# Fourier mode products with images innermost in every layer, chunked spectra loads and four weight buffers

## What was changed

In layers 1 to 3 the spectra no longer go straight into `b_d`. They come in chunks of 32 images and four steps (1024 KB) into the two halves of `x_part`, and VectorE and ScalarE each copy one half of a chunk into `b_d`, the images innermost, as layer 0 has them. A chunk is loaded when the chunk before the last is copied, and a copy stands behind the evacuation of each step. There are four weight buffers in place of two, one new and one in `stats_ax`, in all layers. In layers 1 to 3 the first two weight pairs are loaded at the start of the forward stage and the first two chunks near its end. The semaphores `z_ev` and `z_ea` count single copies now. The matmuls, the evacuations and the stores keep their shapes.

```diff
@@ -167,7 +167,8 @@
 
     def of(self, turn, buf):
 
-        return self.sems[buf], turn * (8 * self.dmas) + (self.credit + 16 * self.dmas - 8 * self.dmas * buf)
+        share = 16 * self.dmas // len(self.sems)
+        return self.sems[buf], turn * share + (self.credit + 16 * self.dmas - share * buf)
 
 
 def build(nc, B, ins, consts, out, spectra, products, field, x_spectra):
@@ -264,6 +265,9 @@
         halved = sb("halved", [128, 2])
         zero = sb("zero", [128, 1])
 
+        b_w_early = sb("b_w_early", [128, 4096])
+        b_w = [b_w_early[:, :], stats_ax[:, 0:4096], bw0, bw1]
+
         ps = ctx.enter_context(nc.psum_tensor("ps", [128, 8, BANK], F32))
 
 
@@ -290,9 +294,9 @@
         a_st = dma_sem("a_st", 1, 32)
 
         b_ld = dma_sem("b_ld", 1, 0)
-        b_wl = dma_sem("b_wl", 2, 0)
+        b_wl = dma_sem("b_wl", 2, 0, bufs=4)
         b_wn = sem("b_wn", 2, 0)
-        b_mm = sem("b_mm", 4, 20, "tensor")
+        b_mm = sem("b_mm", 4, 28, "tensor")
         b_ea = sem("b_ea", 2, 4, "scalar")
         b_ev = sem("b_ev", 2, 4, "vector")
         b_st = dma_sem("b_st", 1, 16)
@@ -455,14 +459,43 @@
             x_pairs = ins["x"].rearrange("(q b) c n -> q (b c) n", b=2)
             x_quarters = x_spectra.rearrange("k r i (g b) m -> k g (r i) (b m)", g=4)
 
+            chunks = spectra.rearrange("k p (q b) m -> k q p (b m)", q=4)
+
             def load_x(k, buf):
                 for g in range(4):
                     sp.dma_start(x_part[32 * g:32 * g + 8, 2048 * buf:2048 * buf + 2048], x_quarters[k, g]).then_inc(z_x.sems[buf], 16)
 
             def one(layer, func):
                 base = layer * NP
+                xbase = layer * NX
+
+                def load_w(k, buf):
+
+                    sp.wait_ge(*b_mm.at(xbase + 2 * k - 7))
+                    sp.sem_inc(sp_turns, 1)
+                    wv = b_w[buf].rearrange("p (x r n) -> p x r n", x=2, r=2)
+                    sp.dma_start(wv[0:64, :, 0], w_pairs["wr"][layer, k]).then_inc(b_wl.sems[buf], 16)
+                    sp.dma_start(wv[0:64, :, 1], w_pairs["wi"][layer, k]).then_inc(b_wl.sems[buf], 16)
+
+                def load_chunk(k, q):
+                    g = 4 * k + q
+                    for copied in (z_ev, z_ea):
+                        sp.wait_ge(*copied.at(xbase + g - 2))
+                        sp.sem_inc(sp_turns, 1)
+                    buf = q % 2
+                    sp.dma_start(x_part[:, 2048 * buf:2048 * buf + 2048], chunks[k, q]).then_inc(b_ld.sems[buf], 16)
+
+                def stored_by(p):
+                    for b in range(2):
+                        sp.wait_ge(*a_st.of((layer - 1) * NP + p - 1 + b, b))
+                        sp.sem_inc(sp_turns, 1)
+
                 if func is ACT.Gelu:
                     first = a_base(layer)
+                    sp.wait_ge(*n_dve.at(layer))
+                    sp.sem_inc(sp_turns, 1)
+                    load_w(0, 0)
+                    load_w(1, 1)
 
 
                     def a_load(p, buf):
@@ -481,50 +514,41 @@
                     with sp.Fori(0, NP // 2 - 2) as j:
                         a_slot(2 * j + 1, 1, True)
                         a_slot(2 * j + 2, 0, True)
+                    stored_by(NP // 2 - 1)
+                    load_chunk(0, 0)
+                    load_chunk(0, 1)
                     a_slot(NP - 3, 1, True)
                     a_slot(NP - 2, 0, False)
                     a_slot(NP - 1, 1, False)
                     a_slot(NP, 0, False)
 
-                xbase = layer * NX
-                def load_w(k, buf):
-
-                    sp.wait_ge(*b_mm.at(xbase + 2 * k - 3))
-                    sp.sem_inc(sp_turns, 1)
-                    wv = b_w[buf].rearrange("p (x r n) -> p x r n", x=2, r=2)
-                    sp.dma_start(wv[0:64, :, 0], w_pairs["wr"][layer, k]).then_inc(b_wl.sems[buf], 16)
-                    sp.dma_start(wv[0:64, :, 1], w_pairs["wi"][layer, k]).then_inc(b_wl.sems[buf], 16)
-                def load_d(k, buf):
-
-                    sp.wait_ge(*b_mm.at(xbase + 4 * k - 5))
-                    sp.sem_inc(sp_turns, 1)
-                    sp.dma_start(b_d[buf], spectra[k].rearrange("p b m -> p (b m)")).then_inc(b_ld.sems[buf], 16)
                 def store(x, buf):
                     sp.wait_ge(*b_ea.at(xbase + x))
                     sp.sem_inc(sp_turns, 1)
                     sp.wait_ge(*b_ev.at(xbase + x))
                     sp.sem_inc(sp_turns, 1)
                     sp.dma_start(prod_w[x], b_o[buf][0:B, :].rearrange("p (g n) -> p g n", g=2)).then_inc(b_st.sems[buf], 16)
-                load_w(0, 0)
                 if func is ACT.Gelu:
-                    for buf in range(2):
-                        sp.wait_ge(*a_st.of((layer - 1) * NP + NP - 2 + buf, buf))
-                        sp.sem_inc(sp_turns, 1)
-                    load_d(0, 0)
+                    load_w(2, 2)
+                    load_w(3, 3)
+                    stored_by(3 * NP // 4 - 1)
+                    load_chunk(0, 2)
+                    stored_by(NP - 1)
+                    load_chunk(0, 3)
+                    load_chunk(1, 0)
+                    load_chunk(1, 1)
                 else:
-                    load_x(0, 0)
-                load_w(1, 1)
-                if func is ACT.Gelu:
-                    load_d(1, 1)
-                else:
-                    load_x(1, 1)
+                    for k in range(4):
+                        load_w(k, k)
+                        if k < 2:
+                            load_x(k, k)
                 with sp.Fori(0, NX // 8 - 1) as j:
                     for v in range(8):
                         store(8 * j + v, v % 2)
                         if v % 2 == 1:
-                            load_w(4 * j + v // 2 + 2, v // 2 % 2)
-                        if v % 4 == 3 and func is ACT.Gelu:
-                            load_d(2 * j + v // 4 + 2, v // 4)
+                            load_w(4 * j + v // 2 + 4, v // 2)
+                        if func is ACT.Gelu:
+                            load_chunk(2 * j + (v + 6) // 4, (v + 2) % 4)
                         elif v % 4 == 3:
                             for g in range(4):
                                 sp.wait_ge(*z_mm[g].at(2 * j + v // 4))
@@ -532,8 +556,8 @@
                             load_x(2 * j + v // 4 + 2, v // 4)
                 for v in range(8):
                     store(NX - 8 + v, v % 2)
-                    if v in (1, 3):
-                        load_w(NX // 2 - 2 + v // 2, v // 2 % 2)
+                    if v < 2 and func is ACT.Gelu:
+                        load_chunk(NX // 4 - 1, v + 2)
 
                 for b in range(2):
                     sp.wait_ge(*c_om.at(base - 1))
@@ -639,11 +663,11 @@
             pool.memset(fc0x[:, :], 0.0).then_inc(s_zero.sem, 1)
             pool.memset(x_part, 0.0).then_inc(s_zero.sem, 1)
             def one(layer, func):
-                with pool.Fori(0, NX // 4) as j:
-                    for v in range(4):
+                with pool.Fori(0, NX // 8) as j:
+                    for v in range(8):
                         wv = b_w[v // 2].rearrange("p (x r n) -> p x r n", x=2, r=2)[:, v % 2]
                         if v % 2 == 0:
-                            pool.wait_ge(*b_wl.of(layer * (NX // 2) + 2 * j + v // 2, v // 2))
+                            pool.wait_ge(*b_wl.of(layer * (NX // 2) + 4 * j + v // 2, v // 2))
 
                         none = zero[0:64, 0:1].to_broadcast([64, M2 * C])
                         pool.tensor_tensor(wv[64:128, 0], none, wv[0:64, 1], ALU.subtract).then_inc(b_wn.sem, 1)
@@ -721,11 +745,11 @@
                 def step_x(j, v, more):
                     x = 8 * j + v
                     if v % 4 == 0:
-                        pe.wait_ge(*z_ev.at(2 * j + v // 4))
-                        pe.wait_ge(*z_ea.at(2 * j + v // 4))
+                        pe.wait_ge(*z_ev.at(x + 3))
+                        pe.wait_ge(*z_ea.at(x + 3))
                     pe.wait_ge(*b_wn.at(x))
                     dv = b_d[v // 4].rearrange("p (y x b) -> p x y b", b=B, y=M2)
-                    wv = b_w[v // 2 % 2].rearrange("p (x r y o) -> p x y r o", x=2, r=2, o=C)[:, v % 2]
+                    wv = b_w[v // 2].rearrange("p (x r y o) -> p x y r o", x=2, r=2, o=C)[:, v % 2]
                     for n in range(4):
                         pe.wait_ge(*(b_ev if n % 2 == 0 else b_ea).at(x - 1, n // 2 + 1))
                         for i in range(4):
@@ -746,10 +770,11 @@
                     for v in range(8):
                         x = 8 * j + v
                         if v % 4 == 0:
-                            pe.wait_ge(*b_ld.of((layer - 1) * (NX // 4) + 2 * j + v // 4, v // 4))
+                            pe.wait_ge(*z_ev.at(xbase + x + 3))
+                            pe.wait_ge(*z_ea.at(xbase + x + 3))
                         pe.wait_ge(*b_wn.at(xbase + x))
-                        dv = b_d[v // 4].rearrange("p (b y x) -> p x y b", b=B, y=M2)
```

(57 more changed lines are left out.)

## The computation

```python
M1, M2, WIDTH, LAYERS = (16, 16, 64, 4)
def _spectral_conv(h, w1, w2):
    xf = jnp.fft.rfft2(h)
    top = jnp.einsum('bixy,ioxy->boxy', xf[:, :, :M1, :M2], w1)
    bot = jnp.einsum('bixy,ioxy->boxy', xf[:, :, -M1:, :M2], w2)
    of = jnp.zeros(xf.shape, dtype=xf.dtype)
    of = of.at[:, :, :M1, :M2].set(top)
    of = of.at[:, :, -M1:, :M2].set(bot)
    return jnp.fft.irfft2(of, s=(h.shape[-2], h.shape[-1]))
h = einsum('bhwi,ic->bhwc', x, fc0_w) + fc0_b          # 3 -> 64 channels, then channels first
for l in range(LAYERS):
    sc = _spectral_conv(h, w1r[l] + 1j * w1i[l], w2r[l] + 1j * w2i[l])
    pw = einsum('bihw,oi->bohw', h, pw_w[l]) + pw_b[l][None, :, None, None]
    y = sc + pw
    y = (y - mean(y)) * rsqrt(var(y) + EPS)            # over images, rows and columns
    h = gelu(y * gamma[l] + beta[l])
h = gelu(h @ fc1_w + fc1_b) @ fc2_w + fc2_b            # then the attention and expert blocks, once
```

## Where the time went without the edit

| | |
|---|---|
| median of the timed runs | 7788.44 us |
| profiled execution, own time | 7806.27 us |
| its span | 7804.4 us |
| busy in the span: PE, PEld, DVE, ACT, POOL | 82%, 53%, 62%, 55%, 6% |
| DMA over the span | 261 GB/s, 16 engines' share 72.3% |
| mode products of layer 1 in the span | about 1562 to 1832 us |
| mode products of layer 0 | about 93 to 329 us |
| transfers of one layer 1 to 3, mode products | spectra in 8 x 4096 KB; weights in 2 x 16 x 512 KB; products out 32 x 1024 KB |

### Its profile

How to read it: one execution, slowest core, us unless ns; L and a number is a source line. 1 busy time by engine, 2 the same in 40 slices (tenths; PEclk the granted TensorE clock), 3 DMA queues, 4 the chain that set the end, 5 groups by cost and what they waited for, 6 DMA issues and landing times.

```text
span 7804.4 us, 327025 instructions
## 1 busy us (share of the span) xinstructions
PE 6405.6 (82%) x142381; PEld 4104.4 (53%) x142381; DVE 4871.4 (62%) x6972; ACT 4294.0 (55%) x4353; POOL 488.9 (6%) x271
## 2 busy tenths in 40 slices
PE   6799968888888788788888688888887999976766
PEld 4677733386666433586666333866664333334444
DVE  3377789914777799517777899147775222235555
ACT  2366655514777555216776555147776888853323
POOL 3300000041000000230000000410000000000000
PEclk8899999989999899999999999899999999988888
DMA  6677789898999899889999898989996333320000
GB/s 184 187 274 272 276 287 314 290 322 303 378 381 385 310 313 313 293 305 362 376 377 379 285 312 286 329 314 378 377 384 259 145 140 140 142 79 4 4 4 4
DMA packets 473101, 2042.36 MB, mean 262 GB/s; under 512 B 63568, under 2 KB 261072, under 8 KB 378832
## 3 DMA queue, kind: packets, MB, share of 16 engines
q1 hardware_dynamic: 472912, 2039.60, 72.3%
HBM read 1261.45 MB, written 775.95 MB: 261 GB/s over the span
## 4 chain that ended last, share of the span: by engine, by line
issue 65%; PE 19%; POOL 5%; DMA 5%; ACT 4%; DVE 2%; ACTq 0%; SPq 0%; POOLq 0%; DVEq 0%
PE ps L859 5%; DMA arena<-field 4%; POOL arena L650 3%; POOL arena L649 2%; PE ps L781 2%; PE ps L868 2%; ACT arena L1272 2%; ACT arena L1366 2%; PE ps L788 1%; DVE arena L1741 1%; PE ps L875 1%; PE ps L805 1%; ACT arena L1345 0%; PE ps L757 0%; PE ps L1122 0%
## 5 line engine op out<-in xcount | busy, mean ns | idle before, releaser
L1272 ACT ACTIVATE arena<-arena,norm 128x1024 f32<-128x1024 f32 x1024 | 1225.2, 1234 | 458.8 <-DMA arena<-field 458.2
L1345 ACT ACTIVATE arena<-ps,small 128x1024 f32<-128x1024 f32 x1024 | 1081.4, 1106 | 586.2 <-PE ps L788 530.0
L1681 DVE BATCH_NORM_STATS2 stats_ax<-arena 128x512 f32 (+1 forms) x2048 | 1263.4, 682 | 210.9 <-ACT arena L1345 210.8
L1279 ACT ACTIVATE arena<-arena,norm 128x1024 f32<-128x1024 f32 x784 | 909.5, 1232 | 703.5 <-DMA arena<-field 680.6
L788 PEld LDWEIGHTS ps<-cst,arena 32*64 32x64 f32 x65536 | 799.4, 134 | 453.5 <-issue 390.0
L781 PE MATMUL ps<-arena,pw 64*64 64x512 f32 x6144 | 817.4, 640 | 250.2 <-ACT arena L1345 244.0
L1614 DVE STREAM_TRANSPOSE arena<-arena 128x1024 f32<-128x1024 f32 x784 | 907.0, 1229 | 29.4 <-ACT arena L1279 29.4
L788 PE MATMUL ps<-cst,arena 32*64 32x64 f32 x65536 | 849.0, 236 | 44.4 <-issue 44.4
L673 PE MATMUL ps<-arena,cst 64*32 64x512 f32 x6272 | 598.6, 593 | 312.7 <-DVE arena L1628 312.7
L689 PE MATMUL ps<-arena,cst 32*32 32x256 f32 x25088 | 753.3, 380 | 39.7 <-issue 21.8
L757 PE MATMUL ps<-arena 128*128 128x128 f32 x3072 | 678.3, 389 | 127.9 <-POOL arena L650 65.1
(11 more groups left out here) (324 smaller groups left out, 6278.8 us busy)
## 6 DMA issues: line engine op xcount, KB each, us to landing
arena<-field SPq DMA_DIRECT2D x448, 2048.0 KB, 9.3
field<-arena SPq DMA_DIRECT2D x256, 2048.0 KB, 12.4
products<-arena SPq DMA_DIRECT2D x128, 1024.0 KB, 5.9
arena<-products SPq DMA_DIRECT2D x256, 512.0 KB, 12.7
spectra<-arena SPq DMA_DIRECT2D x192, 512.0 KB, 4.0
arena<-spectra SPq DMA_DIRECT2D x24, 4096.0 KB, 16.4
arena<-in_wr SPq DMA_DIRECT2D x64, 512.0 KB, 7.1
arena<-in_wi SPq DMA_DIRECT2D x64, 512.0 KB, 8.7
```

The source lines that it names most:

```text
L1272: act.activation(v, v, func, bias=norm[:, 1:2], scale=norm[:, 0:1]).then_inc(s_h.sem, 1)
L1279: act.activation(a_x[buf][:, cols], a_y[buf][:, cols], func, bias=norm[:, 1:2], scale=norm[:, 0:1]).then_inc(a_h.sem, 1)
L1345: act.activation(c_o[1 - buf][:, o:o + 2 * BANK], ps[:, bank:bank + 2, :].rearrange("p a b -> p (a b)"), ACT.Identity, bias=layer_bias).th ...
L1681: dve.bn_stats(stats[:, (p - 1) * 8 + n, :], c_o[1 - buf][:, n * BANK:(n + 1) * BANK]).then_inc(c_bn.sem, 1)
```

## Forecast, written ahead of the run

It took layers 1 to 3's mode products as bound twice, by TensorE and nearly full transfers. From 7788 us it took 81 for these layers and 20 for layer 0: 7687 us, range 7620 to 7750; faster 0.93.

## Timing with the edit

Change in run time: -0.64%.

The changed kernel takes 7745.36 us (four runs, 7735.59 to 7755.15) where the kernel before takes 7794.3 us in the same four rounds: ratio 0.9936, 95% interval 0.9917 to 0.9955, so 49 us less. The profiled spans are 7804.4 and 7745.4 us, 59 us apart.

The account below looks back on a forecast made before the run.

Parts of the forecast that it names:

- the 81 forecast: Mode products of layers 1 to 3, start wait included: 243 in place of 270 us a layer, 81 us for three layers.
- a faster TensorE turns mostly into waiting for transfers: Mode products of layers 1 to 3: the layout costs TensorE some 80 us per layer, but transfers are nearly full (0.98).
- its sum for the stage: Layers 1 to 3, per layer: 213 us of transfers and 30 us for six steps, 243 in place of 270 us.
- Its two parts: Per layer: 79.7 MB less the last six steps' 6.3 MB at 345 GB/s, 213 us; six steps at 5 us, 30.
- The waits for GpSimd's half of the weights: Mode products of layers 1 to 3: 65.1/3 = 22 us of TensorE waits per layer go with four buffers.
- The start wait: TensorE's wait for the first spectra, layers 1 to 3: 21 us per layer shrinks to about 10.
- The rate of the transfers: Product stages of layers 1 to 3: all transfers but the last six steps' reckoned at 345 GB/s.
- The early loads: Forward stage: may be held up a few us per layer; 6 us per layer in the strongest way to the other side.
- Layer 0: Layer 0, where the DMA isn't full: 20 of the 31.9 us of waits for GpSimd counted as gain.
- The copies: Per step 1.2 us on VectorE, 1.0 on ScalarE; mostly beside evacuation, every fourth hidden behind the transfers' wait.

## Looking back

### Why the prediction was half wrong

It forecast 101 us less (7788 to 7687 us) and the kernel took 49 us less, 7745 in place of 7794 (ratio 0.9936, 0.9917 to 0.9955; the two profiled spans are 59 us apart, which lies inside that interval). The direction and the main mechanism held; the sum did not. By the traces, three terms failed. The product stages of layers 1 to 3 gave 71 us of the 81 forecast, as the wait at their start grew and did not shrink; the forward stages took 17.5 us that the sum had left out; and layer 0 gave 3 us of the 20 forecast.

**The main cause of the outcome.** The mode products of layers 1 to 3 got faster because TensorE reads the spectra with the images innermost: its weight load went from 312 to 192 ns (medians), its busy time in a layer's products from 226 to 133 us. Reading that way alone, with nothing else of the change, the kernel took 7734.7 us (ratio 0.9910), and the whole change without it took 7819.8 us (1.0025), slower than before. Of the 93 us only 27 reached the time, for the transfers fill most of the stage (225 of 245 us by their rates, from the last matmul of the forward stage to the last product): with half of each spectra chunk left out, the products of a layer fell from 220 to 190 us, and with the same weight bytes spread on 128 partitions to 198. 16 of the 27 us came in the last eight of the 32 steps (57.9 to 41.6 us), where TensorE had been busy 56.2 of 58 us while the DMA share was 0.76. **This step of the prediction, that a faster TensorE turns mostly into waiting for transfers, was right.** Nearly so was its sum for the stage, 270 to 243 us a layer from the end of the forward stage to the last product: 269 and 245 were measured. Its two parts held as well: 213 us up to the last six steps (measured 212.8), and 30 us for these at TensorE's pace (43.8 before, 32.5 after).

The Trainium skill, "SBUF — State Buffer", section "Door 1: The DMA port swizzle", says that fp32 accesses that step to a new 16-byte line each time pay for it. The 312 and 192 ns agree with its direction; here the step was 256 bytes.

**The waits for GpSimd's half of the weights: forecast to go with four buffers.** The 22 us a layer went, but they were no gain of their own. In the kernel before with the faster reading alone, with two buffers, they rose to 88 us in layer 1, and the kernel was still as fast as with the whole change; in the whole change without the faster reading, TensorE waited 20 us for ScalarE's copies in their place, and the products were 245 us in place of 247.

**The start wait: forecast 21 to 10 us, measured 21.5 to 25.** The step "as two of four chunks and two weight pairs are already there" left out what was issued ahead of the other two chunks: two more weight pairs, 2.1 MB. With these behind the chunks the wait was 14.3 us, the products 4 us longer, and the kernel took 7725.9 us (ratio 0.9911). So 6 of the 10 us of a better order reach the time in each layer, and the change went without them.

**The rate of the transfers.** The sum took all of them at 345 GB/s, the mean of a stretch of before. It held because the change left the mix of transfers as it was; it could not show what any of them costs. The traces show two rates under a full DMA: 206 GB/s while weights go to 64 partitions, 424 GB/s otherwise. With the weights spread on 128 partitions the kernel took 7669.7 us (ratio 0.9834), the stage 218 us a layer in place of 245.

**The early loads: forecast "a few us per layer" and left out of the sum, measured 17.5 us.** The forward stage grew by 9.4 and 7.5 us in layers 2 and 3 and by 0.6 in layer 1. With the same two weight pairs moved to the end of the stage it grew by 9 to 10 us in all three layers, and with the weights spread on 128 partitions, which halves the time of their packets, by 0.6, 5.8 and 4.8. So the growth goes with these transfers and moving them doesn't remove it. Why layer 1 takes them nearly for nothing at its start stays open, and no run leaves them out.

**Layer 0: forecast 20 us, measured 3.** Even these 3 us are not clear of noise: with only the reading in layers 1 to 3 changed, layer 0 took 232.1 us, against 234.8 before and 231.9 after. The waits for GpSimd's half of the weights did go, from 31.9 us to nothing, but another took their place: TensorE's waits for the small loads of the input's spectra rose from 22.9 to 53.7 us, and their issue order behind the weights did not change. Two groups of this stage after (93 to 326 us), the products on two of the weight buffers and the small matmuls that wait for these loads (behind the bar: busy us, mean ns, then idle us before them and what they waited for):

```profile
L757 PE MATMUL ps<-arena 128*128 128x128 f32 x512 | 66.5, 294 | 6.2 <-DVE arena L1675 6.2
L738 PE MATMUL ps<-tok,fc0x 32*128 32x512 f32 x224 | 37.6, 745 | 53.7 <-DMA tok<-x_spectra 53.7
```

No run tried another order there; only the two traces say this.

**The copies: forecast 1.2 us on VectorE and 1.0 on ScalarE, measured 1.8 and 2.0.** They were priced by the evacuations of the same shape in layer 0, which read PSUM. The copies read SBUF with a stride of 256 bytes. VectorE's took 1.07 us (median of 36) where GpSimd was idle and 2.2 us on the mean (60 of them) beside its work, so the excess over 1.2 us comes from there. With the transfers full the copies fit: nearly all their idle time is for the chunk loads. With TensorE's slower reading they do show, as the 20 us a layer above. How much of TensorE's waits for them is their own length once the transfers are lighter is not shown: with the weights on 128 partitions these waits were 84 us in layer 1, less than the 111 of the change as it is.

### What to carry to other kernels

Two bounds that lie close to each other (here TensorE busy 226 us and a DMA share of 0.91 in a stage of 248) must be priced apart before one of them is removed: the second is all that the first can give. Look for the parts of the stage in which they differ, as the gain comes first from there (here the last eight steps). Price a full DMA by kinds of transfer, not by its mean rate, and count what stands ahead of the transfer that is waited for. A load made early has a price in the stage that it moves into: here up to 10 us for 2.1 MB.

### What the runs showed of the hardware

A weight load of 128x128 fp32 took 312 ns with the elements 256 bytes apart and 192 ns with them side by side, and matmul passes followed at 221 and 131 ns of busy time each.

With the DMA full in both cases, transfers into 64 partitions ran at 206 GB/s and transfers of 128 partitions at 424 GB/s; the same bytes in the same 4096-byte packets took 328 or 159 ns each. The Trainium skill, "SBUF — State Buffer", section "Door 1: The DMA port swizzle", has this as a rule: partitions 0 to 63 reach 8 of the 16 ports, about 218 GB/s, and all 128 about 436. The runs agree, with 206 and 424. A fifth of the bytes took a third of the stage's transfer time, an estimate from the two rates. What is queued behind them pays for it too: with two weight pairs put behind two spectra chunks in place of in front of them, the wait at the start of the stage fell from 25 to 14.3 us.

VectorE's copies and GpSimd's work on the weights slow each other. The timeline of after (start, us, what), a copy beside GpSimd and one without:

```profile
1638.86 1.89 POOL L674 TENSOR_TENSOR arena<-zero,arena 64x1024 f32<-64x1024 f32 x1
1639.19 2.46 DVE L1680 COPY arena<-tok 128x1024 f32<-128x1024 f32 x1 [5.90 <-DMA tok<-spectra]
1640.70 2.69 POOL L673 TENSOR_TENSOR arena<-zero,arena 64x1024 f32<-64x1024 f32 x1
...
1648.02 1.07 DVE L1680 COPY arena<-tok 128x1024 f32<-128x1024 f32 x1
```

The copy takes 2.46 us in place of 1.07, and the GpSimd operation behind it 2.69 in place of 1.89. The copy starts while GpSimd is at work and ends 0.90 us after that operation, so most of its 2.46 us is waiting. The Trainium skill, "SBUF — State Buffer", section "Who interferes with whom", describes a port pair that GpSimd and a VectorE copy in a 2-port mode lock against each other for a whole instruction; these durations agree with it, though no run shows in which mode the copies ran. ScalarE's copy of the same shape took 2.0 us with and without GpSimd at work.
